# Attention's constants and first loads moved ahead, page copies issued one per tile, in a fused attention and adapter kernel

**Profile.** The page is one execution under the profiler, slowest core; times in us unless marked ns, Lnnn a source line. Parts: engine busy times, 40 slices in busy tenths (PEclk is TensorE's granted clock), DMA queues, the critical chain, the costliest instruction groups (busy, mean ns, idle before and its releaser), DMA issues. The chain is left out here.

```text
span 2371.7 us, 53973 instructions
## 1 busy us (share of the span) xinstructions
PE 2302.1 (97%) x15264; PEld 2074.2 (87%) x15264; DVE 1744.9 (74%) x3870; ACT 1647.8 (69%) x4614; POOL 845.4 (36%) x823
## 2 busy tenths in 40 slices
PE   8999999997998999999999999999987999999998
PEld 7887888886998999999999999999985777777776
DVE  5798999965997999999999999999976222222222
ACT  4887888855997999999999999999975222222221
POOL 0332333313332333333333333333324444444443
PEclk9999999998999999999999999999999999999999
DMA  5334434446997888988989888888857333333331
GB/s 201 90 116 134 134 115 118 131 137 224 350 351 258 292 303 296 300 283 292 298 297 301 291 287 294 296 302 296 297 171 239 107 93 99 98 97 98 96 94 62
DMA packets 422143, 494.26 MB, mean 208 GB/s; under 512 B 39557, under 2 KB 342709, under 8 KB 419640
## 3 DMA queue, kind: packets, MB, share of 16 engines
q1 hardware_dynamic: 376312, 346.16, 44.4%
q0 software_dynamic: 45760, 147.31, 18.9%
HBM read 289.90 MB, written 88.08 MB: 159 GB/s over the span
## 5 line engine op out<-in xcount | busy, mean ns | idle before, releaser
L923 PE MATMUL banks<-a_probsT,a_v 128*128 128x128 f32 x4096 | 544.4, 276 | 15.4 <-ACT a_probsT L780 11.2
L923 PEld LDWEIGHTS banks<-a_probsT,a_v 128*128 128x128 f32 x4096 | 500.0, 192 | 16.5 <-issue 7.8
L746 POOL DMA_INDIRECT a_v<-in_v_rows,a_vrow_now x256 | 266.5, 1041 | 598.5 <-PE banks L937 536.4
L836 DVE CUSTOM_DVE_ANT_0 a_scores<-banks,a_mask 128x544 f32<-128x544 f32 x512 | 369.3, 721 | 80.3 <-PE banks L885 60.8
L773 ACT ACTIVATE a_probs<-a_scores,a_nmax 128x544 f32<-128x544 f32 x512 | 387.1, 756 | 7.8 <-DVE a_nmax L836 5.7
L780 ACT COPY a_probsT<-banks 128x512 f32<-128x512 f32 x512 | 301.5, 589 | 115.6 <-PE banks L899 115.6
L883 PE MATMUL banks<-a_kqhi 128*128 128x272 f32 x1024 | 338.6, 331 | 8.3 <-DVE a_kqlo L826 8.3
L529 PE MATMUL banks<-p_wh,p_xh 128*128 128x512 f32 x768 | 300.8, 392 | 13.1 <-DVE p_wl L390 7.5
L899 PE MATMUL banks<-a_ident,a_probs 128*128 128x128 f32 x2048 | 307.4, 273 | 0.8 <-DVE a_probs L850 0.8
L1135 POOL DMA_INDIRECT f_down<-in_down,f_down_now x192 | 217.4, 1132 | 243.4 <-PE banks L1316 198.0
L529 PE MATMUL banks<-p_wh,p_xl 128*128 128x512 f32 x768 | 300.5, 391 | 0.0
(11 more groups left out here) (122 smaller groups left out, 4735.0 us busy)
## 6 DMA issues: line engine op xcount, KB each, us to landing
a_kqraw<-a_kcache SPq DMA_DIRECT2D x448, 128.0 KB
e_first_keys<-a_kcache SPq DMA_DIRECT2D x432, 128.0 KB
q_scratch<-p_xstage SPq DMA_DIRECT2D x128, 256.0 KB, 2.8
o_scratch<-a_oT SPq DMA_DIRECT2D x128, 256.0 KB, 5.8
f_o_raw<-o_scratch SPq DMA_DIRECT2D x128, 256.0 KB, 2.9
e_first_keys<-q_scratch SPq DMA_DIRECT2D x32, 512.0 KB
a_kqraw<-q_scratch SPq DMA_DIRECT2D x32, 512.0 KB
p_wraw<-in_w_all SPq DMA_DIRECT2D x11, 1024.0 KB, 5.7
```

Source lines behind the costliest of these rows:

```text
L746: pool.indirect_dma_start(v[:, par, j, :], None, a["v_rows"], bass.IndirectOffsetOnAxis(ap=vrow_now[:, par, j:j + 1], axis=0))\
L836: dve.tensor_tensor_reduce(scores[:, par, :].rearrange("q (a k) -> q a k", a=2), ps[:, 2 * par:2 * par + 2, 0:HALF_KEYS], mask[:, (n // HK ...
L923: last = pe.matmul(ps[:, OUT_BANK + half, P * place:P * place + P], v[:, b_par, j, D * (n % HK):D * (n % HK) + D], probsT[:, par, j, :], s ...
```

**Timings so far.**

- time, median of 3 runs: 2372.01 us (2366.86 to 2372.67)
- the profiled execution: 2373.53 us, span 2371.7 us
- granted clock of TensorE, mean: 0.989
- TensorE busy: 2302.1 us (97%)
- VectorE, ScalarE, GpSimd busy: 1744.9, 1647.8, 845.4 us
- idle of TensorE by its waits: 21.5 us L1274, 11.2 and 4.1 us L923, 8.3 us L883, 7.5 and 5.6 us L529

**Reference program.**

```python
q, k, v = x @ Wq.T, x @ Wk.T, x @ Wv.T            # split in heads of 128
q, k = rope(rmsnorm(q, q_norm_w), pos), rope(rmsnorm(k, k_norm_w), pos)
kc = k_cache[block_table].reshape(bsz, L, HK, D)  # 64 x 16 pages of 32 rows
vc = v_cache[block_table].reshape(bsz, L, HK, D)
k_all, v_all = concatenate([kc, k]), concatenate([vc, v])
valid = concatenate([arange(L) < cache_seqlens, ones])
probs = softmax(where(valid, q @ k_all.T * SCALE, -1e30))
x = x + (probs @ v_all) @ Wo.T
x = x + (x @ base1.T + bias1 + x @ A1[id1].T @ B1[id1].T)
x = x + (x @ B2[id2].T @ A2[id2].T)
x = x + (x @ W3.T + bias3 + 2 * (x @ A3[id3] @ B3[id3]))
```

**Modification.** Buffers and semaphores for the positions of the keys, the identity matrix, the lengths in float and the page numbers of three sequences are allocated ahead of the projection. GpSimd makes the positions and the identity in the projection's block, VectorE the lengths and row numbers there. The sixteen page copies of sequence 0 are issued one behind each tile of the fourth chunk, instead of all behind its last tile. In attention's block the queue issues sequence 1's query, keys and pages first and then the new values of sequences 0 and 1; GpSimd issues the gathers of sequence 0 at once, from the row numbers themselves, then makes sequence 1's mask and issues its gathers. From sequence 2 on, a gather waits for the matmuls over the cached values of the sequence two before, and no longer for those over its new values too.

```diff
--- before.py
+++ after.py
@@ -92,10 +92,17 @@
         self.first_keys = sb("first_keys", [P, (NPP + 1 + REP) * HK * PSIZE])
         self.first_blocks = self.first_keys[:, :].rearrange("d (j h s) -> d j h s", h=HK, s=PSIZE)
         self.seqlen_i = sb("seqlen_i", [P, BATCH], I32)
+        self.seqlen = sb("seqlen", [P, BATCH])
         self.vrow = sb("vrow", [P, BATCH * CACHED // P], I32)
         self.row_in_page = sb("row_in_page", [P, 1])
+        self.pages = sb("pages", [1, 3 * NPP], I32)
+        self.key_pos = sb("key_pos", [P, KEYS])
+        self.ident = sb("ident", [P, P])
         self.kq_loaded = [ctx.enter_context(nc.semaphore(f"e_kq_loaded{par}")) for par in range(2)]
         self.loaded = ctx.enter_context(nc.semaphore("e_loaded"))
+        self.ident_ready = ctx.enter_context(nc.semaphore("e_ident_ready"))
+        self.key_pos_ready = ctx.enter_context(nc.semaphore("e_key_pos_ready"))
+        self.rows_ready = ctx.enter_context(nc.semaphore("e_rows_ready"))
 
 
 def project(nc, ps, a, scratch, early):
@@ -125,7 +132,6 @@
 
         angle, sine, cosine = in_keys(0), in_keys(1), in_keys(2)
         turns = cosine.bitcast(I32)
-        page_numbers = sb("page_numbers", [1, NPP], I32)
         warm = sb("warm", [P, 1])
         cos_w = sb("cos_w", [P, 2, TILES, D])
         sin_w = sb("sin_w", [P, 2, TILES, D])
@@ -233,15 +239,15 @@
 
             page = [sp.alloc_register(f"first_page{j}") for j in range(NPP)]
 
-            def load_first_pages():
-
-                sp.wait_ge(sin_done, 1)
-                sp.wait_ge(pages_loaded, 16)
-                sp.load(page, page_numbers[0:1, :])
-                for j in range(NPP):
-                    at = sp.snap(page[j], min_val=0, max_val=PAGES - 1)
-                    sp.dma_start(early.first_blocks[:, j, :, :], a["k_cacheT"][:, bass.ds(at, 1), :, :])\
-                      .then_inc(early.kq_loaded[0], 16)
+            def load_first_page(j):
+
+                if j == 0:
+                    sp.wait_ge(sin_done, 1)
+                    sp.wait_ge(pages_loaded, 16)
+                    sp.load(page, early.pages[0:1, 0:NPP])
+                at = sp.snap(page[j], min_val=0, max_val=PAGES - 1)
+                sp.dma_start(early.first_blocks[:, j, :, :], a["k_cacheT"][:, bass.ds(at, 1), :, :])\
+                  .then_inc(early.kq_loaded[0], 16)
 
             def load_first_heads():
 
@@ -266,12 +272,12 @@
                     m = n // 2 - TURN_LAG
                     if n % 2 == 1 and kind_of(kind, 2 * m) in ("k", "q"):
                         store(pair, m, kind_of(kind, 2 * m))
-                    if kind == 1 and n == PAIR - 1:
-                        load_first_pages()
+                    if kind == 1 and n >= TILES:
+                        load_first_page(n - TILES)
                     if kind == LAST and n == TILES + TILES // 2:
                         load_first_heads()
 
-            sp.dma_start(page_numbers[:, :], a["block_table"][:, 0:NPP]).then_inc(pages_loaded, 16)
+            sp.dma_start(early.pages[:, :], a["block_table"][:, NPP:4 * NPP]).then_inc(pages_loaded, 16)
             over_pairs(sp, body)
             for par in range(2):
                 sp.wait_ge(v_stored[par], 16 * V_UNITS // 2)
@@ -286,6 +292,10 @@
             pool.dma_start(early.seqlen_i[:, :], a["seqlen_all"]).then_inc(early.loaded, 16)
             pool.dma_start(early.vrow[:, :], a["page_of_row"]).then_inc(early.loaded, 16)
             pool.dma_start(early.row_in_page[:, :], a["row_in_page"]).then_inc(early.loaded, 16)
+            pool.iota(early.key_pos[:, 0:CACHED], pattern=[[1, CACHED]], base=0, channel_multiplier=0,
+                      allow_small_or_imprecise_dtypes=True).then_inc(early.key_pos_ready, 1)
+            pool.memset(early.key_pos[:, CACHED:KEYS], -1.0).then_inc(early.key_pos_ready, 1)
+            build_identity(pool, early.ident, early.ident_ready)
             pool.memset(minus_half[:, :], -0.5).then_inc(exponent_ready, 1)
             pool.wait_ge(exponent_ready, 1)
 
@@ -437,6 +447,10 @@
                                               in1=second, op0=ALU.mult, op1=ALU.mult))
             assert done == TABLE_STEPS, done
             dve.sem_inc(sin_done, 1)
+            dve.wait_ge(early.loaded, 48)
+            dve.tensor_copy(early.seqlen[:, :], early.seqlen_i[:, :]).then_inc(early.rows_ready, 1)
+            dve.tensor_scalar(early.vrow[:, :], early.vrow[:, :], float(PSIZE), early.row_in_page[:, 0:1],
+                              ALU.mult, ALU.add).then_inc(early.rows_ready, 1)
 
             def mean_squares(pair, j):
 
@@ -553,7 +567,6 @@
         HALVES = HK // HALF_HEADS
         SLOTS = 4
         HALF_KEYS = KEYS // 2
-        SETUP_STEPS = 2
 
 
         OUT_BANK = 6
@@ -567,9 +580,8 @@
         kqhi = sb("kqhi", [P, RING, KEYS + P], F32R)
         kqlo = sb("kqlo", [P, RING, KEYS + P], F32R)
         v = sb("v", [P, 2, KEY_TILES, HK * D])
-        key_pos = sb("key_pos", [P, KEYS])
+        key_pos, ident, seqlen = early.key_pos, early.ident, early.seqlen
         mask = sb("mask", [P, 2, KEYS])
-        seqlen = sb("seqlen", [P, BATCH])
         seqlen_now = sb("seqlen_now", [P, 2])
         vrow = early.vrow
         vrow_now = sb("vrow_now", [P, 2, GATHERS], I32)
@@ -583,7 +595,6 @@
         probsT_new = sb("probsT_new", [P, 2, P])
         oT = sb("oT", [P, HALVES, HALF_HEADS * REP * SEQ])
         block_table = sb("block_table", [1, NPP * (BATCH + 2)], I32)
-        ident = sb("ident", [P, P])
 
         kcache_loaded = sem("kcache_loaded")
         block_table_loaded = sem("block_table_loaded")
@@ -593,10 +604,7 @@
         o_stored = [sem("o_stored0"), sem("o_stored1")]
         pool_passed = sem("pool_passed")
         dve_passed = sem("dve_passed")
-        ident_ready = sem("ident_ready")
-        key_pos_ready = sem("key_pos_ready")
         zeroed = sem("zeroed")
-        setup_done = sem("setup_done")
         now_ready = sem("now_ready")
         mask_ready = sem("mask_ready")
         kq_hi_ready = sem("kq_hi_ready")
@@ -695,12 +703,12 @@
 
 
             sp.dma_start(block_table[:, :], a["block_table"]).then_inc(block_table_loaded, 16)
-            sp.wait_ge(block_table_loaded, 16)
+            sp.load(page, early.pages[0:1, NPP:3 * NPP])
+            load_keys(1, 1, 0, a["k_cacheT"])
             sp.wait_ge(zeroed, 1)
             load_new_v(0, 0)
-            fetch_pages(1)
             load_new_v(1, 1)
-            load_keys(1, 1, 0, a["k_cacheT"])
+            sp.wait_ge(block_table_loaded, 16)
             for b in range(CACHE_PARTS):
                 sequence(b, b % 2, a["k_cacheT"], b)
             sp.wait_ge(kcache_loaded, 16 * CACHE_PARTS)
@@ -716,40 +724,38 @@
 
         @block.gpsimd
         def _(pool):
-            pool.iota(key_pos[:, 0:CACHED], pattern=[[1, CACHED]], base=0, channel_multiplier=0,
-                      allow_small_or_imprecise_dtypes=True).then_inc(key_pos_ready, 1)
-            pool.memset(key_pos[:, CACHED:KEYS], -1.0).then_inc(key_pos_ready, 1)
-            build_identity(pool, ident, ident_ready)
-            pool.wait_ge(setup_done, SETUP_STEPS)
+            pool.wait_ge(early.key_pos_ready, 2)
+            pool.wait_ge(early.rows_ready, 2)
+
+            def fetch_values(par, rows):
+
+                for j in range(GATHERS):
+                    pool.indirect_dma_start(
+                        v[:, par, j, :], None, a["v_rows"],
+                        bass.IndirectOffsetOnAxis(ap=rows[:, j:j + 1], axis=0)).then_inc(v_loaded[par][j], 16)
+
+            def make_mask(par, lengths):
+
+                pool.tensor_scalar(mask[:, par, :], key_pos[:, :], lengths, MASKED, ALU.is_ge, ALU.mult)\
+                    .then_inc(mask_ready, 1)
 
             def gather(i, par):
 
-                b = 2 * i + par
-                if not isinstance(b, int):
-                    b = pool.snap(b)
-
+                b = pool.snap(2 * i + par)
                 for j in range(GATHERS):
                     wait(pool, v_loaded[par][j], 16 * i)
                 pool.tensor_copy(vrow_now[:, par, :], vrow[:, bass.ds(GATHERS * b, GATHERS)])\
                     .then_inc(now_ready, 1)
-
-
                 pool.tensor_copy(seqlen_now[:, par:par + 1], seqlen[:, bass.ds(b, 1)]).then_inc(now_ready, 1)
-                wait_all(pool, pool_passed, (now_ready, 2 * (b + 1)), (scores_masked, HK * (b - 1)))
-                if not (isinstance(b, int) and b == 0):
-                    pool.tensor_scalar(mask[:, par, :], key_pos[:, :], seqlen_now[:, par:par + 1], MASKED,
-                                       ALU.is_ge, ALU.mult).then_inc(mask_ready, 1)
-
-
-                wait_all(pool, pool_passed, (mask_ready, b + 1), (group_done, HALVES * (b - 1)))
-                for j in range(GATHERS):
-                    pool.indirect_dma_start(
-                        v[:, par, j, :], None, a["v_rows"],
-                        bass.IndirectOffsetOnAxis(ap=vrow_now[:, par, j:j + 1], axis=0))\
```

(24 more changed lines are left out.)

**Predicted.** The prediction took TensorE to set the pace in the projection and to be full in attention behind its start. It summed 8.1 us (projection) and 7.5 us (start of attention) to 15.6 us, from 2372.0 to 2356.4 us, range 2350 to 2363.

**Outcome.** The edit hardly moved the run time (-0.41%).

| | before | after |
|---|---|---|
| time, median | 2372.34 us (6 runs, 2366.86 to 2373.16) | 2361.99 us (6 runs, 2359.61 to 2363.31) |
| ratio, 95% interval | | 0.9959 (0.9946 to 0.9972) |
| the profiled execution | 2373.53 us, span 2371.7 us | 2359.61 us, span 2357.8 us |
| granted clock, mean | 0.989 | 0.992 |

The change takes away 10.4 us by the medians, 9.7 us by the ratio.

A forecast was written before the change was run, and what follows sets the result against it.

The forecast's parts named there:

- 8.1 us from the projection: Projection, 180 to 240 us: 36 lost matmuls at 0.226 us each, low clock included, all expected back.
- 7.5 us from the start of attention: Start of attention: sequence 1's first cast at most 9.5 us sooner, less 2 us taken off.
- nothing behind them changes: Attention after its start: all unchanged and TensorE full there, so the gain stays; no term in the sum.
- at most 9.5 us sooner: Start of attention: sequence 1's first cast could come at about 564 rather than 573.5.
- 2 us for the new values and the low clock: Start of attention: taken off for sequence 0's new values queued behind all eighteen loads, and for the low clock.
- The pages were to leave 1.2 us into the block: Start of attention: sequence 1's pages issued from about 544.5 instead of 555.75.
- they were to land 20 us into it: Start of attention: sequence 1's pages land near 563, where ScalarE had waited for them until 573.48.
- The late new values: Start of attention: sequence 0's new values may be late behind all eighteen loads; part of the 2 us taken off.
- The way to a slower kernel: Attention: early page copies crowd out first gathers and new values, transfers fall behind each sequence; about 2380 us, slower 0.03.

**Why the prediction was right in its range, and where it missed.**

The forecast was 2356.4 us with a range of 2350 to 2363, as a sum of 8.1 us from the projection and 7.5 us from the start of attention, with the claim that nothing behind them changes. The measured time is 2361.99 us, a gain of 10.4 us where 15.6 were forecast: a third of the gain is missing, and the time lies 1.0 us below the range's upper end. That it lies inside owes something to luck, since the gather rule, for which the forecast had no term, gave some of the loss back; without it the kernel took 2363.46 us, outside the range.

**The main cause of the outcome is the hole in the projection.** Before the change, sixteen page copies were issued ahead of the fifth chunk's weights; the weights left the queue at 198.03 us, VectorE stood idle for 9.49 us, and TensorE got through 230 matmuls in a stretch of 60 us that otherwise holds 266. After it the weights leave at 188.11 us and the stretch holds 267. The forecast took 8.1 us for this from the matmul counts; attention starts 7.8 us sooner in the traces, and the spread copies alone take 7.6 us off the median (2365.26 us against 2372.85 in the same turns). This step was right. It was the copies' place, not their number at a time: with the burst kept but put in the middle of the chunk, the kernel took 2361.66 us, the same as with the copies spread (2361.99). The count of matmuls was the right measure: TensorE's idle time alone, 5.65 us, leaves out what it lost at the low clock that followed (0.94 granted over the 60 us).

**The start of attention came close in sum, with its parts mis-sized.** The forecast had sequence 1's first cast at most 9.5 us sooner, less 2 us for the new values and the low clock: 7.5 us. The trace shows 7.05 us. From attention's first cast it took 30.2, 31.2 and 30.0 us in the three profiled kernels with the old start (before, with the spread copies alone, and with the buffers moved too), and 23.2 to 25.5 us in five with the new one, so about 6 us on the whole. The pages were to leave 1.2 us into the block; they leave 3.5 us into it (538.96 against 535.43), since the queue first reads the page numbers into registers, for which the sum had no term. And they were to land 20 us into it, but are awaited until 23.2. From 545 to 555 us the DMA engines are full, at 383 and 396 GB/s: two sequences' gathers, 4.19 MB, run in the same stretch as the pages. Holding back the second sequence's gathers shows that this crowd delays the pages: both waits at sequence 1 vanish, and its first cast comes 18.4 us after attention's. So "at most 9.5 us sooner", which is 20.7 us into the block, was also too low a ceiling, and the crowd took 4.8 us of what was there. But then a wait of 3.9 us comes at sequence 2, and the time is 2361.21 us, hardly less. The late new values, which the forecast feared, do make TensorE wait for 4.1 us, but behind the same pages: with them issued first, the kernel took 2362.37 us, and the wait for the pages grew from 4.5 to 7.4 us. The Trainium skill, DMA: Bandwidth & Descriptors, Issuing engines are not separate DMA queues, has it that transfers started by SyncE and by GpSimd run on the same 16 DMA engines and interleave; these traces agree: SyncE's queue, with the pages, moved 86 GB/s beside the gathers (550 to 556 us) and 334 GB/s where GpSimd's were held back (548 to 552 us).

**The step that failed is that everything behind stays as it was.** TensorE is full in steady attention, from which the forecast concluded that its pace is fixed. It isn't: before, and with the spread copies alone, the stretch from the cast after the wait for the copied cache to the last turned probabilities takes 1035.3 and 1034.6 us; in all six profiled kernels with the new buffers where this stretch can be marked it takes 1036.6 to 1037.9, mean 1037.2, so 2.2 us more, of the 5.2 us that are missing. The cause is where the buffers lie. With nothing of attention's half but the places of its four buffers, the kernel took 2367.57 us against 2365.26 without, a difference within what the two intervals allow by chance, but in the traces a sequence took 18.734 us instead of 18.699, and the stretch 1037.41 us instead of 1034.60. Two suspects were cleared: with the old gather rule put back the pace stayed at 2.3417 us a head, and with the gathers two heads later at 2.3416. In the traces of before and after, all of the 4.6 ns a head lie in intervals that begin at a score matmul, which reads the split keys and queries: 1.7 ns more behind the first of three, twice a head, 2.7 more between the two threes, and 1.5 less behind the last. The other intervals are the same within 0.1 ns. Which of the shifted buffers does it, and by what, is open.

**A step was missing: the gather rule.** The change also lets each gather of cached values leave 3.0 us sooner. The forecast gave it no term. With the old rule put back alone the kernel took 2363.46 us, 1.5 us more, which the intervals alone don't make certain. But the traces agree: ScalarE's wait for the first pages from the copied cache is 8.1 to 9.1 us in the four with the old rule and 6.2 to 7.5 in the four with the new one. With each gather released two heads later than in the changed kernel it doesn't arise, and the time is 2353.65 us, 8.3 us less (7.1 by the ratios, whose intervals don't overlap). In the changed kernel a gather of 2 MB is issued amid the pages on which ScalarE waits; released later, it follows them, and the queue's wait for the last part of the copied cache falls from 7.5 to 4.3 us. The gather's bytes are what held the pages up: beside them, from 704 to 714 us, SyncE's queue moved 112 GB/s and GpSimd's 206, and with the later release SyncE's moved 352 GB/s from 702 to 708 us. So early release is not good in itself, nor is late: it matters what the gather's bytes run beside.

Together, for attention's half: about -6 us at its start, -1.5 us by the gather rule, +2.3 us by the places. That makes -5, where the medians say -3.3 (2365.26 to 2361.99); the difference is within the intervals of the two ratios, each about 1.2 thousandths (3 us) to either side. Of the 5.2 us missing from the forecast, the projection accounts for 0.5, the start of attention for 1.5 and the places for 2.3, less 1.5 that the gather rule gave back; the other 2.4 us stay open and are no more than these intervals.

The way to a slower kernel that the forecast named, early page copies that crowd the gathers until each sequence falls behind (2380 us), did not come: the crowd was there, at 0.90 of the DMA engines between 540 and 580 us, but TensorE is busy throughout from 580 to 700 us in both kernels.

**What to carry to other kernels.**

In an in-order queue, ask of each burst what stands directly behind it: moving sixteen copies away from ahead of one load of weights was worth 7.6 us, and it made no measurable difference whether they were then spread or not (2361.99 and 2361.66 us). Where transfers crowd, look at what the awaited ones share the engines with, and try to release the others later as well as earlier; here two heads later took away 8.3 us, more than the hole in the projection. And don't take "this stage is untouched" from the instructions alone: when buffers move, read the engine's count of instructions in a steady stretch on both sides.

**What the runs showed of the hardware.**

- Transfers of SyncE's queue are slower while GpSimd's queue has its own in flight: the queue with the pages moved at 86 GB/s beside a gather's 308 (550 to 556 us in the kernel after) and at 334 GB/s alone (548 to 552 us, the second gathers held back). Between 550 and 556 us the two queues run nearly as many packets of data, 451 of GpSimd's and 502 of SyncE's, but a gather's have 4096 bytes and SyncE's 1024: the gather takes 3.6 times the bytes.
- The pace of TensorE in steady attention depends on where buffers lie, by 0.2%: 5547 and 5548 matmuls in 640 us with the old places, 5536 to 5538 in all profiled kernels with the new ones, with DMA at 0.87 to 0.88 in all and the granted clock at 1.00. The Trainium skill, SBUF — State Buffer, SBUF: two separate sides, says that within the engine side only the port pair shared by GpSimd and VectorE contends and that TensorE never waits on anyone. The measured 0.2% came with a change of places alone; no run here shows whether it is contention.
- Thirty-two page numbers read into registers held the queue for 2.2 us: its instruction of 535.41 us in the kernel after, which takes 0.30, is followed by the first load at 537.89, and the read between them runs from 535.75 to 537.87.
- A wait of TensorE costs more than its length. In the kernel before, its waits at the start of attention are followed by a granted clock of 0.50 (1.2 GHz of 2.4) from 545 to 550 us, 0.57 from 560 to 565 and 0.71 from 575 to 580. In the kernel with the gathers released two heads later the whole stretch of 700 to 760 us runs at 1.00, and it has 523 matmuls, where the kernel after with the old gather rule, with one wait of TensorE of 6.8 us in it, runs at 0.94 and has 446: at the rate of the first, 0.115 us each, 77 matmuls are 8.8 us.
